# Last stage: attention maps as two planes, 7x7 convolution with two column offsets per pass, x loaded by one DMA

## What was changed

The maps become two planes in DRAM, (NB, 2, 264, 264) instead of (NB, 264, 2, 264). Ga_rows holds, for each quarter, 28 partitions: two column offsets (0 and 1) x two maps x seven row offsets, each partition with eight contiguous rows of 264. The convolution takes 4 passes at column offsets 0, 2, 4 and 6 instead of 7 passes; the eighth column's weights are zeros. The fetch is 8 DMAs of 14 partitions instead of 4 DMAs; x comes by one DMA of 128 partitions instead of four of 32.

```diff
+DYS = 7
+SHIFTS = 2
+DXS = 4
-DXS = 7
...
-    MW = MAPW - 2
-    K = 2 * DXS
+    K = 2 * DYS
...
-        rows = sb("rows", [P, 2, RA, MW])
+        rows = sb("rows", [P, 2, RA, MAPW])
...
-                    sp.dma_start(w_att[C * q:C * q + K, :, :], io["att_w"].rearrange("x k c -> k x c")).then_inc(small, 16)
+                    sp.dma_start(w_att[C * q:C * q + SHIFTS * K, :, :], io["att_w"].rearrange("x k c -> k x c")).then_inc(small, 16)
...
-                    for q in range(Q):
-                        sp.dma_start(x_in[C * q:C * q + C, :],
-                                     bass.AP(x3.tensor, n.b() * (C * HW) + (q * QR + n.k * RA) * W, [[HW, C], [1, AE]])).then_inc(x_full, 16)
+                    sp.dma_start(x_in[:, :], bass.AP(x3.tensor, n.b() * (C * HW) + n.k * AE, [[QR * W, Q], [HW, C], [1, AE]])).then_inc(x_full, 16)
...
                     for q in range(Q):
-                        sp.dma_start(rows[C * q:C * q + K, m.r % 2, :, :],
-                                     bass.AP(maps.tensor, m.b() * plane + (QR * q + m.k * RA) * 2 * MAPW,
-                                             [[MAPW, K], [2 * MAPW, RA], [1, MW]])).then_inc(r_full[m.r % 2], 16)
+                        for s in range(SHIFTS):
+                            part = slice(C * q + K * s, C * q + K * s + K)
+                            sp.dma_start(rows[part, m.r % 2, :, :].rearrange("p r w -> p (r w)"),
+                                         bass.AP(maps.tensor, m.b() * plane + (QR * q + m.k * RA) * MAPW + s,
+                                                 [[MAPW * MAPW, 2], [MAPW, DYS], [1, RA * MAPW]])).then_inc(r_full[m.r % 2], 16)
...
-                                                        rows[C * q:C * q + C, m.r % 2, 2 * j:2 * j + 2, d:d + W], start=(d == 0), stop=(d == DXS - 1),
+                                                        rows[C * q:C * q + C, m.r % 2, 2 * j:2 * j + 2, 2 * d:2 * d + W], start=(d == 0), stop=(d == DXS - 1),
...
-    maps = dram("maps", (NB, MAPW, 2, MAPW))
+    maps = dram("maps", (NB, 2, MAPW, MAPW))
```

More of the change, by code:

```diff
@@ L1500, in save @@
                     for q in range(Q):
-                        sp.dma_start(bass.AP(maps.tensor, n.b() * plane + (PAD + QR * q + n.k * RA) * 2 * MAPW + PAD,
-                                             [[2 * MAPW, RA], [MAPW, 2], [1, W]]),
+                        sp.dma_start(bass.AP(maps.tensor, n.b() * plane + (PAD + QR * q + n.k * RA) * MAPW + PAD,
+                                             [[MAPW, RA], [MAPW * MAPW, 2], [1, W]]),
                                      ca[C * q:C * q + RA, n.r % 2, :, :]).then_inc(ca_out[n.r % 2], 16)
@@ L1584, in conv @@
                         pe.wait_ge(f_ready, n.count())
-                    pe.wait_ge(r_full[m.r % 2], m.uses(2) * 64 + 64)
+                    pe.wait_ge(r_full[m.r % 2], m.uses(2) * (64 * SHIFTS) + 64 * SHIFTS)
                     if not n.live and m.after(1):
@@ L1630, in normalise @@
                         act.wait_ge(coef_ready, n.b() + 1)
-                    act.wait_ge(x_full, n.count() * 64)
+                    act.wait_ge(x_full, n.count() * 16)
                     if n.after(XR):
@@ L1844, in layouts @@
         "conv3_T": a(L3_conv_conv_w).reshape(C, 2 * C).T, "conv3_b": a(L3_conv_conv_b),
-        "att_w": a(L3_conv_convout_w).transpose(3, 2, 1, 0).reshape(7, 14, C), "att_b": a(L3_conv_convout_b),
+        "att_w": np.concatenate([a(L3_conv_convout_w).transpose(3, 1, 2, 0).reshape(7, 14, C), np.zeros((1, 14, C), np.float32)]).reshape(4, 28, C), "att_b": a(L3_conv_convout_b),
     }
```

## The program it belongs to

```python
def _L3_conv_ref(x, mlp_w, mlp_b, conv_w, conv_b, convout_w, convout_b):
    ...
    gate = jax.nn.sigmoid((m + a) * mlp_w[0, 0] + 2.0 * mlp_b[0])      # 2x2 max + 2x2 mean
    product = (xb * gate[:, :, :, None, :, None]).reshape(B, C, H, W)
    cat = jnp.concatenate([product, x], axis=1)
    out = lax.conv_general_dilated(cat, conv_w, (1, 1), 'SAME', dimension_numbers=DN) + conv_b[None, :, None, None]
    fs = out
    cm = jnp.max(out, axis=1, keepdims=True)
    ca = jnp.mean(out, axis=1, keepdims=True)
    att = lax.conv_general_dilated(jnp.concatenate([cm, ca], axis=1), convout_w, (1, 1), 'SAME', dimension_numbers=DN)  # 7x7, 2 -> 32
    att = att + convout_b[None, :, None, None]
    return jax.nn.sigmoid(att) * fs
...
x = x + _L3_conv_ref(_gn(x), ...)
```

## Where the time went without the edit

| | before |
|---|---|
| median of 3 runs | 9721.81 us (9717.28 to 9723.03) |
| profiled execution: time, span | 9720.09 us, 9718.4 us |
| mean granted TensorE clock | 0.891 |
| busy share of the span | PE 76%, DVE 78%, ACT 41%, POOL 11% |
| 7800 to 8100 us, inside the last stage | PE 264.93 us, DVE 219.19, ACT 176.35 of 300; granted clock 0.98; DMA share 0.94 |

### One profiled run, no edit

The page is one execution under the profiler, slowest core; times in us unless marked ns, Lnnn a source line. Parts: engine busy times, 40 slices in busy tenths (PEclk is TensorE's granted clock), DMA queues, the critical chain, the costliest instruction groups (busy, mean ns, idle before and its releaser), DMA issues. The chain is left out here.

```text
span 9718.4 us, 262885 instructions
## 1 busy us (share of the span) xinstructions
PE 7369.5 (76%) x114118; PEld 3890.5 (40%) x114118; DVE 7586.3 (78%) x6593; ACT 3984.0 (41%) x2886; POOL 1054.0 (11%) x1557
## 2 busy tenths in 40 slices
PE   8868885888888888544577577757779488888887
PEld 4553332333333333111344344434446245555554
DVE  7647776999999999799688688868852577777773
ACT  4410002444444444333345344535432355555553
POOL 0001110000000000010111111111110022222222
PEclk9979997999999999766789799979889799999999
DMA  9769997778788797788799899989979499999998
GB/s 324 244 184 350 349 316 173 224 207 244 221 215 233 213 238 214 177 179 172 169 244 254 185 246 253 248 190 254 248 182 242 87 165 172 167 170 169 170 173 130
DMA packets 1841601, 2087.93 MB, mean 215 GB/s; under 512 B 720966, under 2 KB 1475340, under 8 KB 1816716
## 3 DMA queue, kind: packets, MB, share of 16 engines
q1 hardware_dynamic: 1607564, 1534.59, 66.4%
q0 software_dynamic: 182016, 512.34, 20.7%
q10 hardware_dynamic: 51712, 37.76, 1.3%
HBM read 1390.67 MB, written 693.64 MB: 214 GB/s over the span
## 5 line engine op out<-in xcount | busy, mean ns | idle before, releaser
L1144 PE MATMUL sd_ps_d<-sd_tile,sd_diag 32*32 32x512 f32 x27648 | 1117.0, 662 | 568.6 <-DMA sd_tile<-x 555.6
L700 PE MATMUL ve_ps<-ve_S,held_w_dir 128*128 128x512 f32 x2048 | 1148.7, 644 | 493.5 <-DVE ve_S L686 489.3
L675 DVE TENSOR_TENSOR_SCAN ve_S<-ve_gate,ve_xn 128x1024 f32<-128x1024 f32 x512 | 1145.4, 2279 | 74.2 <-DMA ve_gate<-gates 46.3
L1030 DVE TENSOR_TENSOR_SCAN sd_S<-sd_gate,sd_xn 128x2048 f32<-128x2048 f32 x256 | 1131.5, 4420 | 45.5 <-PE sd_ps L1103 36.4
L681 DVE TENSOR_TENSOR_SCAN ve_M<-ve_gate,ve_S 128x1024 f32<-128x1024 f32 x512 | 1145.4, 2279 | 2.9 <-DVE ve_S L678 2.8
L1034 DVE TENSOR_TENSOR_SCAN sd_M<-sd_gate,sd_S 128x2048 f32<-128x2048 f32 x256 | 1132.7, 4425 | 8.8
L701 PE MATMUL ve_ps<-ve_M,held_w_neg 128*128 128x512 f32 x2048 | 1116.0, 628 | 0.0
L1592 PE MATMUL ga_ps<-ga_rows,ga_w_att 32*32 32x512 f32 x28672 | 1020.5, 616 | 110.1 <-DMA ga_rows<-maps 83.3
L784 ACT ACTIVATE ve_img<-ve_ps 128x1024 f32<-128x1024 f32 x256 | 492.2, 1923 | 1329.0 <-PE ve_ps L701 1329.0
L1144 PEld LDWEIGHTS sd_ps_d<-sd_tile,sd_diag 32*32 32x32 f32 x27648 | 649.5, 108 | 940.7 <-issue 780.8
L700 PEld LDWEIGHTS ve_ps<-ve_S,held_w_dir 128*128 128x128 f32 x2048 | 394.1, 202 | 1113.6 <-issue 609.5
(11 more groups left out here) (188 smaller groups left out, 10075.8 us busy)
## 6 DMA issues: line engine op xcount, KB each, us to landing
ve_gate<-gates SPq DMA_DIRECT2D x518, 512.0 KB, 5.5
sp_xin<-x SPq DMA_DIRECT2D x128, 1024.0 KB
iv_xin<-x SPq DMA_DIRECT2D x128, 1024.0 KB, 15.5
x<-iv_xin POOLq DMA_DIRECT2D x128, 1024.0 KB, 8.9
ve_img<-x SPq DMA_DIRECT2D x64, 2048.0 KB
pb<-ve_img SPq DMA_DIRECT2D x64, 2048.0 KB
sd_x_in<-x SPq DMA_DIRECT2D x512, 256.0 KB, 8.4
sd_pb_in<-pb SPq DMA_DIRECT2D x512, 256.0 KB
```

What stands on the lines that cost most here:

```text
L675: dve.tensor_tensor_scan(flat(S[:, d, :], r), flat(gate[d], r), flat(xn, r), 0.0, ALU.mult, ALU.add).then_inc(step, 1)
L700: nc.tensor.matmul(out, w_pos[:, first + d, :], S[:, d, e], start=(d == 0 and extra is None), stop=False)
L1030: dve.tensor_tensor_scan(order(S[:, d, :], d), order(g, d), order(xs, d), 0.0, ALU.mult, ALU.add).then_inc(step, 1)
L1144: last = nc.tensor.matmul(ps_d[C * j:C * j + C, q, :].rearrange("p (r w) -> p r w", w=W), diag[C * q:C * q + C, tap, :], tile[C * q:C * q ...
```

## A guess before measuring

The loop from mix through ga_xn, gate and sigmoid to the next mix was taken to bound regular steps. Gains of 50, 50 and 10 us, less 50 for DMA and clock, left 55 to 60: 9665 us, range 9585 to 9800.

## On the chip

The edit cost 27.2% of the run time.

| | before | after |
|---|---|---|
| median of 4 runs | 9722.42 us (9717.28 to 9730.36) | 12371.12 us (12365.17 to 12372.2) |
| ratio to before | | 1.2722, 95% interval 1.27 to 1.2744 |
| profiled execution: time, span | 9720.09, 9718.4 us | 12372.2, 12370.2 us |
| mean granted TensorE clock | 0.891 | 0.80 |
| one step of the last stage, mean over 8000 to 9300 us | 15.6 us | 36.1 us |

The kernel became 27% slower. (A step's mean is 1300 us over the number of steps in that stretch, counted by the 512 packets of 2048 bytes by which one step's product is added to y.) Until the last stage the traces agree within 14 us: the first ga_xn starts at 7575.29 us before and at 7589.27 us after. The rest of the loss lies in the 128 steps: 20.5 us each by the means over 8000 to 9300 us, some 2620 us.

The account below looks back on a forecast made before the run.

Parts of the forecast that it names:

- the DMA term: Fetch of the last stage: twice the bytes at a DMA share of 1.01 costs part of the gain; 50 us including the clock.
- the clock: Mix in the last stage: TensorE idles about 3.8 us ahead of it and may slow; 50 us together with the fetch's bytes.
- the loop through ga_xn: Regular steps: mix, ga_fresh, ga_xn, pooling, gate, sigmoid, next mix; the change was said to leave it as it is.
- The strongest case against: Mix in nearly every step at 1.2 instead of 2.4 GHz, 1.7 us more, about 9800 us; chance of slower 0.26.
- The convolution's saving: Last stage: four passes instead of seven save 3.3 us of TensorE per step, 420 us in all, little on the path.
- the 55 to 60 us expected: Whole kernel: net gain, from 110 us at best less 50 us for DMA and clock.
- The regular steps: About 112 steps of the last stage gain at most 0.3 to 0.6 us each, some 50 us.
- A step with an image's first convolution: At each of 16 image starts the convolution is on the path and gets 3.3 us shorter, some 50 us.
- the 10 us counted there: Last steps, where only convolutions remain: little gain, 10 us, since the DMA engines are loaded there too.

## Review

### Why the prediction was wrong

The prediction was 9665 us with a range of 9585 to 9800; 12371 us were measured.

**The main cause of the measured outcome** is that the two changed access patterns confine their DMAs to few of the 16 DMA engines, and to the same ones. X by one DMA has the four quarters as its outermost source dimension and runs on 4 engines; each fetch of the maps has the two planes outermost and runs on 2. The two engines that carry both have 56 row packets, 32 x packets and 32 y packets in a step, some 39 us of packet time, and the step takes 36.1 us instead of 15.6 while the mean DMA share falls from 0.92 to 0.35. With x by four DMAs alone the changed kernel took 11488 us, with the fetch cut by plane alone 10731, and with both 9780, beside 9699 for the kernel before on that chip. In the kernel before, x by one DMA alone cost 1019 us.

**The step that failed** is the DMA term: "the fetch carries twice the bytes in fewer, longer pieces, while the DMA engines already show a share of 1.01", for which, together with the clock, 50 us were counted. It reasoned with the bytes and the mean share of all 16 engines. The bytes and the long pieces matter little: the kernel that keeps them but spreads them takes 9780 us. How many engines an access pattern uses was not looked at. And x by one DMA had no term at all: the prediction said that the change leaves the loop through ga_xn as it is, but ga_xn reads x, waits 2182.8 us for it in the changed kernel, and that load alone costs 1019 us. The strongest case against, the clock at about 9800 us, was the wrong one.

**The convolution's saving** had the right size on TensorE: 3.3 us less per step were expected, and with 4 of the 7 passes in the kernel before it went from 7.64 to 4.47 us, at an image start from 9.27 to 6.05. That little of it lies on the path also holds: 128 x 3.2 us are 410 us of TensorE, and this kernel gained 82. But the terms behind the 55 to 60 us expected did not come out, and that the total is of the same order is in part luck. The regular steps, which were to gain some 50 us before the deductions, became longer, 14.87 instead of 14.69 us. A step with an image's first convolution gained 5.0 us and not 3.3 (16.71 instead of 21.73), as TensorE also waited less for the fetched rows there, 3.9 us on average instead of 5.6. At the end, where only convolutions remain, the sigmoids follow each other by 8.7 us on average (7 intervals from 9556.40 to 9617.16 us) instead of 10.5 (6 intervals from 9636.44 to 9699.73 us); from the last ga_xn to the end 31 us were gained, so the 10 us counted there were too few.

**The clock**: half speed in the mix after an idle of 3.8 us was feared in nearly every step. With 4 passes in the kernel before, the mix was slow in 67 of 101 regular steps: its first half took 2.00 us after an idle of 2.85 and 2.06 after 3.50, instead of 1.15, but in another step 1.15 after 3.46, so what decides is open. The granted clock went from 0.97 to 0.90. Behind a slow mix the next began 15.11 us later, behind a fast one 13.93, and 14.63 in the kernel before. By these figures, 112 regular steps without slow mixes would have gained some 78 us (an estimate). Ga_fresh's waits for the mix say about the same: 3.59 us on average (402.4 us in 112 times) against 2.64 before (295.6 us in 112 times), 107 us given back. So the clock, and not the DMA engines' load, took the regular gain: that kernel has the same DMAs. In the changed kernel itself the clock is 0.69 in the last stage, but there TensorE waits for data, and with the DMAs spread the clock is 0.86 and most of the loss is gone.

**Still open**: why the first fetch of an image takes longer in the changed kernel with both repairs. That kernel's profiled span is 60 us above that of the kernel before, and 56 of them lie in 15 steps with an image's first convolution, 25.45 us each instead of 21.73, where TensorE waits 11.7 us on average for the fetched rows instead of 5.6. The doubled bytes and the seven engines instead of 14 could each do it, and no run spread this fetch over more engines. Its regular steps take 14.91 us on average, less than the 16.7 us of packet time summed for the busiest engine, so that sum does not explain the rest.

### What to carry to other kernels

Before merging several DMAs into one, or adding a dimension to an access pattern, look at its outermost dimension on both sides: it says how many DMA engines may share the work, and 2 or 4 there can cost far more than any number of saved issues. Sum the packets on the busiest engine, not the bytes over all: a DMA share near 2/16 with everything waiting for a DMA is the sign of it. And a shorter matmul stage in front of a wait lengthens TensorE's idle, so the gain may be lost to a slower clock in what follows: here the regular steps gained nothing from 3.2 us less convolution. A mean step over steps of two kinds hides this, so take the kinds apart.

### What the runs showed of the hardware

- The 4-byte packets at the end of DMAs count the engines of each: 153 a step on SyncE's queue in the kernel before, 51 in the changed one, 112 with x by four DMAs, 151 with the fetch cut by plane, 208 with both and 93 in the kernel before with x by one DMA, where the outermost dimensions give 152, 52, 112, 148, 208 and 92. So 7 and 14 are possible counts, not only powers of two.
- DMAs of few engines pile up on the same ones: with x on 4 and rows on 2 the kernel took 2649 us longer (12371 against 9722). Undone one at a time they gave back 883 us (x) and 1640 us (rows), both at once 2591.
- One engine took 0.356 us on average for a piece of 8448 bytes (23.7 GB/s, changed kernel) and 0.105 us for one of 1048 bytes (10 GB/s, kernel before), so the long pieces of the changed fetch are the better ones for an engine, once spread.
- SyncE's issues seem to be held back when the engines behind its queue are full: with 56 row packets a step on two engines eight fetches took 22.90 us to issue, while sixteen shorter ones, on seven engines and with x spread as well, took 7.22.

The last figure is from the timeline of the changed kernel with both repairs:

```profile
8818.08 7.22 SPq L1498 DMA_DIRECT2D ga_rows<-maps  x16
```
